# Context load stage: row copies on ScalarE, squares on GpSimd, distances stored step-last

## The edit

The rows 96 to 99 are loaded per unit by the sync queue, and each unit waits for its own four copies. GpSimd squares all five chunks, and ScalarE's squares of the fifth are gone. ScalarE copies the products to `rows_s` (`rows_out`), and takes the squares and the scaling of the slots. `prod` is laid out as [context row, lane, step] instead of [context row, step, lane]: VectorE's stores write consecutive words, and the wave's transposes read words that are 70 apart.

```diff
...
@@ -90,7 +89,7 @@
         ctx_n = sb("ctx_n", [P, B * C, D])
 
         region_x = sb("region_x", [P, B * L])
-        squares = region_x[:, 3536:3536 + 4 * POOL_SQ * D].rearrange("p (r h c d) -> p r h c d", r=2, h=2, d=D)
+        squares = region_x[:, 3536:3536 + 4 * TC * D].rearrange("p (r h c d) -> p r h c d", r=2, h=2, d=D)
         ctx_t = region_x[:, 7072:7072 + RINGC * TN].rearrange("p (r n) -> p r n", n=TN)
         rows_s = region_x[:, 9072:9072 + 2 * TN].rearrange("p (r n) -> p r n", n=TN)
 
@@ -105,7 +104,7 @@
         ht_s = region_x[:, 0:2 * Q * B * SP].rearrange("p (r q n) -> p r q n", r=2, q=Q)
 
         region_d = sb("region_d", [P, STEPS * P])
-        prod = region_d[:, :].rearrange("p (s l) -> p s l", l=P)
+        prod = region_d[:, :].rearrange("p (l s) -> p l s", s=STEPS)
 
         mask = region_d[:, 0:C * B * SP].rearrange("p (c b s) -> p c b s", c=C, b=B)
         under = region_d[:, 7680:7680 + 2 * B * S].rearrange("p (r b s) -> p r b s", r=2, b=B)
@@ -331,9 +329,9 @@
 
         def diagonal(q, c0, c1):
 
-            base = prod[0:N, c0, lane(2 * q, c0):lane(2 * q, c0) + 1]
+            base = prod[0:N, lane(2 * q, c0), c0:c0 + 1]
             return bass.AP(tensor=base.tensor, offset=base.offset,
-                           ap=[list(base.ap[0]), [LPB, 2], [P + 1, c1 - c0], [P, S]])
+                           ap=[list(base.ap[0]), [LPB * STEPS, 2], [STEPS + 1, c1 - c0], [1, S]])
 
         CT_BANKS, PROD_BANKS, TURN_BANKS = (0, 1, 2), (3, 4), (5, 6)
         SMALL_ALL = 16 * 9
@@ -357,10 +355,11 @@
 
             for u in range(UN):
                 t, q = unit(u)
-                for b in (2 * q, 2 * q + 1):
-                    sp.dma_start(ctx_v[0:MAIN, b, TC * t:TC * t + TC, :],
-                                 ctx_in[b, TN * t:TN * t + TN, :].rearrange("(c p) d -> p c d", p=N)[0:MAIN, :, :])\
-                      .then_inc(ctx_part[u], 16)
+                for p0, p1 in ((0, MAIN), (MAIN, N)):
+                    for b in (2 * q, 2 * q + 1):
+                        sp.dma_start(ctx_v[p0:p1, b, TC * t:TC * t + TC, :],
+                                     ctx_in[b, TN * t:TN * t + TN, :].rearrange("(c p) d -> p c d", p=N)[p0:p1, :, :])\
+                          .then_inc(ctx_part[u], 16)
                 if u == 2:
                     sp.dma_start(se_n[:, :, :], slot_embeds.rearrange("e t d -> (e t) d").rearrange("(k p) d -> p k d", p=P))\
                        .then_inc(se_in, 16)
@@ -410,9 +409,9 @@
             g.iota(key_row[:, :], pattern=[[4, N]], base=4 - 4 * N, channel_multiplier=0,
                    allow_small_or_imprecise_dtypes=True).then_inc(consts, 1)
 
-            g.memset(prod[:, 0:C - 1, :], PAD_D2).then_inc(pads, 1)
-            g.memset(prod[:, S:STEPS, :], PAD_D2).then_inc(pads, 1)
-            g.memset(prod[:, C - 1:S, 0:P:LPB], PAD_D2).then_inc(pads, 1)
+            g.memset(prod[:, :, 0:C - 1], PAD_D2).then_inc(pads, 1)
+            g.memset(prod[:, :, S:STEPS], PAD_D2).then_inc(pads, 1)
+            g.memset(prod[:, 0:P:LPB, C - 1:S], PAD_D2).then_inc(pads, 1)
             g.memset(tiny[:, :], TINY).then_inc(pads2, 1)
             g.memset(lane_sel[:, :], 0.0).then_inc(pads, 1)
             pool.wait_ge(pads, 4)
@@ -428,14 +427,12 @@
 
             for u in range(UN):
                 t, q = unit(u)
-                if u == 0:
-                    pool.wait_ge(ctx_rest, 16 * B)
-                pool.wait_ge(ctx_part[u], 32)
+                pool.wait_ge(ctx_part[u], 64)
                 if u >= 1:
                     pool.wait_ge(sq_up, u)
                 if u >= 2:
                     pool.wait_ge(aa_pool, u - 1)
-                rows = ctx_v[0:N, 2 * q:2 * q + 2, TC * t:TC * t + POOL_SQ, :]
+                rows = ctx_v[0:N, 2 * q:2 * q + 2, TC * t:TC * t + TC, :]
                 g.tensor_tensor(squares[0:N, u % 2, :, :, :], rows, rows, ALU.mult).then_inc(sq_up, 1)
 
             pool.wait_ge(dist_ps, ND)
@@ -465,17 +462,11 @@
                 a.activation(xt_s[:, t * P:(t + 1) * P], bank(XT_BANKS[n][t])[:, 0:P], ACT.Copy,
                              scale=scale).then_inc(xt_up, 1)
 
-            for b in range(B):
-                act.dma_start(ctx_v[MAIN:N, b, :, :],
-                              ctx_in[b, :, :].rearrange("(c p) d -> p c d", p=N)[MAIN:N, :, :]).then_inc(ctx_rest, 16)
-
             act.wait_ge(consts, 4)
             for i, scale in enumerate((1.0, TIE, EXIT, -1.0)):
                 a.activation(scaled_i[:, i, :], ident[:, :], ACT.Copy, scale=scale).then_inc(scaled_i_up, 1)
             roots(1, 0)
             roots(1, 1)
-            nsq = [0]
-
             def context_out(u, h):
 
                 t, q = unit(u)
@@ -486,27 +477,38 @@
                 a.activation(ctx_t[:, i % RINGC, :], bank(CT_BANKS[i % 3])[:, 0:TN], ACT.Copy,
                              accum_out=csum_g[:, 2 * q + h, t:t + 1]).then_inc(ctx_up, 1)
 
-            def norms(u):
+            def rows_out(u):
 
                 t, q = unit(u)
-                for h in range(2):
-                    c = TC * t + POOL_SQ
-                    if nsq[0] >= 2:
-                        act.wait_ge(aa_act, nsq[0] - 1)
-                    a.activation(junk_a[0:N, nsq[0] % 2, :], ctx_v[0:N, 2 * q + h, c, :], ACT.Square,
-                                 accum_out=aa_n[0:N, lane(2 * q + h, c):lane(2 * q + h, c) + 1]).then_inc(aa_act, 1)
-                    nsq[0] += 1
-
-            for u in range(UN):
-                context_out(u, 0)
-                context_out(u, 1)
+                act.wait_ge(prod_ps, u + 1)
+                if u == 0:
+                    act.wait_ge(bb_up, TT)
+                if u >= 2:
+                    act.wait_ge(turned_ps, 2 * (u - 1))
+                a.activation(rows_s[:, u % 2, :], bank(PROD_BANKS[u % 2])[:, 0:TN], ACT.Identity,
+                             bias=bb_n[:, q:q + 1]).then_inc(rows_up, 1)
+
+            for u in range(UN + 1):
+                if u < UN:
+                    context_out(u, 0)
+                    context_out(u, 1)
                 if u == 0:
                     act.wait_ge(xt_ps, TT)
                     a.activation(xt_s[:, :], bank(7), ACT.Copy, scale=-2.0).then_inc(xt_up, 2)
-                norms(u)
-                if u == 7:
-                    act.wait_ge(se_sum, 1)
-                    a.activation(se_r[:, :], se_r[:, :], ACT.Sqrt).then_inc(se_root, 1)
+                if u >= 1:
+                    rows_out(u - 1)
+                if u == 5:
+
+                    act.wait_ge(se_in, 16)
+                    for k in range(KS):
+                        a.activation(se_t[:, k * D:(k + 1) * D], se_n[:, k, :], ACT.Square,
+                                     accum_out=se_sq[:, k:k + 1]).then_inc(se_sum, 1)
+                    act.wait_ge(se_sum, KS)
+                    a.activation(se_r[:, :], se_sq[:, :], ACT.Sqrt, scale=1.0 / D).then_inc(se_root, 1)
+                if u == 9:
+                    act.wait_ge(se_inv, 1)
+                    for k in range(KS):
+                        a.activation(se_n[:, k, :], se_n[:, k, :], ACT.Copy, scale=se_r[:, k:k + 1]).then_inc(se_up, 1)
 
             for n in range(WEIGH_LAG + NSP):
                 if n < ND:
@@ -639,10 +641,8 @@
 
                 t, q = unit(u)
                 i = 2 * u + h
-                if i == 0:
-                    pe.wait_ge(ctx_rest, 16 * B)
                 if h == 0:
-                    pe.wait_ge(ctx_part[u], 32)
+                    pe.wait_ge(ctx_part[u], 64)
                 if i >= 3:
                     pe.wait_ge(ctx_up, i - 2)
                 for c in range(TC):
@@ -734,7 +734,7 @@
                         pe.wait_ge(relu_up, n - 2)
                     s0, s1 = DSPANS[n]
                     for s in range(s0, s1):
-                        last = T.transpose(bank(n % 3)[:, (s - s0) * N:(s - s0 + 1) * N], prod[0:N, s, :],
+                        last = T.transpose(bank(n % 3)[:, (s - s0) * N:(s - s0 + 1) * N], prod[0:N, :, s],
                                            ident[0:N, 0:N])
                     last.then_inc(dist_ps, 1)
                 if n == SMALL_AT:
@@ -1030,24 +1030,15 @@
             for t in range(TT):
                 dve.wait_ge(xn_up, t + 1)
                 if t >= 2:
-                    dve.wait_ge(dve_c, done[0] - 1)
-                mark(v.tensor_tensor_reduce(junk_v[:, t % 2, :], xn_s[:, t, :], xn_s[:, t, :], 1.0, 0.0,
-                                            ALU.mult, ALU.add, bb_n[:, t:t + 1]))
-
-            def rows_out(u):
-
-                t, q = unit(u)
-                dve.wait_ge(prod_ps, u + 1)
-                if u >= 2:
-                    dve.wait_ge(turned_ps, 2 * (u - 1))
-                v.tensor_scalar(rows_s[:, u % 2, :], bank(PROD_BANKS[u % 2])[:, 0:TN], bb_n[:, q:q + 1], None,
-                                ALU.add).then_inc(rows_up, 1)
+                    dve.wait_ge(bb_up, t - 1)
```

(37 more changed lines are left out.)

## What the kernel has to compute

```python
def _pairwise_euclidean(a, b):
    aa = jnp.sum(a * a, axis=-1)[:, None]
    bb = jnp.sum(b * b, axis=-1)[None, :]
    return jnp.sqrt(jnp.maximum(aa + bb - 2.0 * a @ b.T, 0.0))

def _align_one(small, large):          # small = context, large = layernorm(x)
    D = _pairwise_euclidean(small, large)
    R = _dtw_cost(D)                   # r = d + min(up, left, diag)
    i_idx, j_idx, valid = _backtrack(R, T_small, T_large)
    return zeros(T_large, d).at[j_idx].add(small[i_idx] * valid)

x = x + tanh(g_xattn[0]) * vmap(_align_one)(ctx_1024, layernorm(x))
x = x + tanh(g_ffn[0])   * soft_moe(layernorm(x), slot_embeds, w1, w2)   # slots are RMS-normalised
x = x + tanh(g_xattn[1]) * (layernorm(x) @ W1.T + sum(ctx_1024) @ W2.T / 1500 + b)
x = x + tanh(g_ffn[1])   * top2_moe(layernorm(x), ...)
```

## Where the time went without the edit

| what | value |
|---|---|
| time, median of 3 runs | 326.54 us (326.25 to 327.37) |
| the profiled execution | 327.1 us, its span 325.3 us |
| busy over the span | PE 223.4 us, DVE 213.9, ACT 143.2, POOL 30.2 |
| first context transpose / first wave transpose | 15.72 us / 59.22 us |
| busy from 30 to 40 us | DVE 9.97, PE 7.25, ACT 5.37, POOL 4.88 us |
| busy from 70 to 80 us (wave) | DVE 10.00, PE 5.81, ACT 5.55 us |
| eviction of a context transpose (L486) | 0.58 us and 0.20 us for its sum |
| five wave transposes (L737), from 72.05 us | 1.04 us |
| issue of the 24 context copies (L361) | 2.31 to 32.8 us |

### Its profile

How to read it: one execution, slowest core, us unless ns; L and a number is a source line. 1 busy time by engine, 2 the same in 40 slices (tenths; PEclk the granted TensorE clock), 3 DMA queues, 4 the chain that set the end, 5 groups by cost and what they waited for, 6 DMA issues and landing times.

```text
span 325.3 us, 4340 instructions
## 1 busy us (share of the span) xinstructions
PE 223.4 (69%) x1315; PEld 141.3 (43%) x1315; DVE 213.9 (66%) x1039; ACT 143.2 (44%) x322; POOL 30.2 (9%) x35
## 2 busy tenths in 40 slices
PE   5099667455556443000008998999999899999996
PEld 5076333432223111000007993623333677777786
DVE  5459999899999996888888776921221452332122
ACT  4077552656655444000021755966455047434430
POOL 6076462000000000000000000000000000000000
PEclk9679997955555555555558999999999769999999
DMA  8999700600000004200000000000000000000000
GB/s 110 149 242 240 164 0 2 226 33 0 4 0 0 1 0 165 93 0 1 0 1 0 2 2 1 2 0 0 2 1 0 2 0 0 2 1 0 2 0 28
DMA packets 17916, 12.01 MB, mean 37 GB/s; under 512 B 1629, under 2 KB 15718, under 8 KB 17894
## 3 DMA queue, kind: packets, MB, share of 16 engines
q1 hardware_dynamic: 17382, 11.50, 15.6%
q10 hardware_dynamic: 512, 0.25, 0.5%
HBM read 11.52 MB, written 0.23 MB: 36 GB/s over the span
## 4 chain that ended last, share of the span: by engine, by line
PE 46%; DVE 40%; issue 5%; DMA 4%; ACT 3%; ACTq 1%; DVEq 0%
PE ps L929 9%; PE ps L916 8%; DVE region_w L1137 7%; DVE xsq_s L1159 6%; DVE xsq_s L1153 5%; PE ps L825 5%; PE ps L836 5%; DMA ctx_n<-in_ctx_dram 4%; PE ps L761 4%; DVE m_s L1130 3%; DVE xsq_s L1152 3%; DVE region_x L1114 3%; DVE region_d L1067 3%; DVE region_w L1127 3%; PE ps L649 2%
## 5 line engine op out<-in xcount | busy, mean ns | idle before, releaser
L750 PE MATMUL ps<-keys_x,ones 128*100 128x344 f32 x4 | 2.6, 802 | 44.5 <-ACT keys_x L549 44.5
L929 PEld LDWEIGHTS ps<-region_w,region_x 128*128 128x128 f32 x256 | 29.6, 192 | 2.2 <-issue 2.0
L618 ACT ACTIVATE region_x<-ps,b_t 128x448 f32<-128x448 f32 x32 | 20.0, 633 | 23.6 <-PE ps L916 21.2
L1137 DVE TENSOR_TENSOR_SCAN region_w<-m_s,region_w 128x100 f32<-128x100 f32 x70 | 29.7, 424 | 1.0 <-ACT region_w L519 0.6
L929 PE MATMUL ps<-region_w,region_x 128*128 128x128 f32 x256 | 29.7, 275 | 0.0
L713 PE MATMUL ps<-region_x,scaled_i 128*128 128x500 bf16 (+2 forms) x15 | 8.3, 553 | 30.3 <-ACT region_x L525 27.8
L595 ACT ACTIVATE region_d<-ps,d_inv 128x512 f32<-128x512 f32 x32 | 20.1, 684 | 16.5 <-PE ps L825 16.5
L916 PE MATMUL ps<-xt_s,region_x 128*128 128x448 f32 x64 | 25.7, 545 | 0.5 <-ACT xt_s L465 0.5
L439 POOL TENSOR_TENSOR region_x<-ctx_n 100x1024 f32<-100x1024 f32 x12 | 22.8, 1901 | 23.2 <-DVE aa_n L1050 13.8
L1159 DVE CUSTOM_DVE_ANT_0 xsq_s<-xsq_s,region_x 128x101 f32<-128x101 f32 x70 | 18.6, 266 | 6.1 <-ACT region_x L536 1.9
L1153 DVE SCALAR_TENSOR_TENSOR xsq_s<-key,keys 128x100 f32<-128x100 f32 x70 | 21.9, 313 | 0.0
(11 more groups left out here) (183 smaller groups left out, 477.8 us busy)
## 6 DMA issues: line engine op xcount, KB each, us to landing
ctx_n<-in_ctx_dram SPq DMA_DIRECT2D x24, 240.0 KB, 6.4
region_x<-in_L_ffn_W_dram SPq DMA_DIRECT2D x1, 2048.0 KB, 9.0
w_s<-in_L_ffn_w_dram SPq DMA_DIRECT2D x2, 256.0 KB, 5.3
se_n<-n_L_ffn_slot_embeds_dram SPq DMA_DIRECT2D x1, 256.0 KB, 8.5
ctx_n<-in_ctx_dram ACTq DMA_DIRECT2D x8, 30.0 KB
x_s<-in_x_dram SPq DMA_DIRECT2D x2, 112.0 KB
out_dram<-x_s SPq DMA_DIRECT2D x4, 56.0 KB
wc_n<-in_L_xattn_W_dram SPq DMA_DIRECT2D x1, 128.0 KB
```

The costliest lines, as they stand in the source:

```text
L929: last = T.matmul(dst, ht_s[:, e % 2, q, t * P:(t + 1) * P], ew2_s[:, e, q, :], start=(q == 0), stop=(q == Q - 1))
L1137: v.tensor_tensor_scan(cost[:, s + 1, 1:R], m_s[:, s % 3, :], cost[:, s + 1, 1:R], cost[:, s + 1, 0:1], ALU.min, ALU.add).then_inc(wave_r, 1)
```

## A guess before measuring

The load stage was taken as bound by a late first unit and slow VectorE: 11 + 32 = 43 us, with pipeline 48 to 49, 10.5 us less than 59.2. Predicted time 316.0 us, between 310.5 and 322.

## Timing with the edit

Change in run time: -4.9%.

| | before | after |
|---|---|---|
| time, median of four | 326.95 us | 311.56 us |
| ratio, 95% interval | | 0.9506 [0.9408, 0.9605] |
| span of the profiled execution | 325.3 us | 307.7 us |
| first context transpose starts | 15.7 us | 7.6 us |
| first store of distances starts | 23.9 us | 18.2 us |

The four executions of after took 309.1, 309.5, 313.6 and 314.0 us; the profiled one is that of 309.5, so its span shows a gain of 17.6 us where the medians show 15.4. The ratio leaves out the execution of 314.0 us, which counts as a slow one.

A forecast was written before the change was run, and what follows sets the result against it.

The forecast's parts named there:

- VectorE set the pace, and relieving it pays until TensorE's 2.5 us per unit: Load stage: VectorE, slowest at 3.21 us per unit, falls to 2.8, or about 2.5 with cheaper stores; TensorE takes 2.5.
- the 6 us that the forecast named: Load stage before: slot work takes VectorE about 6 us once, on top of its 3.21 us per unit.
- The late first unit is a separate cost: Start of the load stage: the first unit, needing only its own 512 KB, starts near 11 us rather than 15.7.
- The chain of the sum: Load stage: start at 11 us, 32 for twelve units, then two units of pipeline, ending at 48 to 49 us.
- 2.7 us per unit: Load stage after: pace taken for each of twelve units, as all engines lie near TensorE's 2.5 us, DMA about level.
- Strided wave transposes don't reach the end: Wave: VectorE bounds five steps at 4.56 us, TensorE needs 2.7, so strided weight loads may more than double without effect.
- The feared four times as long: Wave, the other side: strided transposes take 0.8 us instead of 0.2, TensorE 5.7 per five steps; time about 329 us.
- Consecutive stores: Load stage: if consecutive stores get cheaper, VectorE takes about 2.5 us per unit instead of 2.8.

## Review

### Why the prediction was right, and what it sized wrong

The main cause of the gain is that the load stage ends 14.3 us earlier: the first wave transpose starts at 44.9 us instead of 59.2. Two things make it up, and they add, to within 1.1 us by the runs that had one of them without the other. From the first store of distances to that transpose the stage took 35.3 us before and 26.7 after, 8.6 us less, because VectorE is no longer the slowest engine: 5.5 us of it is the slots' work, which had held up two units. The rest is the pace, 2.72 us per unit on VectorE against TensorE's 2.50, and a shorter end of the stage. And the first store itself came at 18.2 us instead of 23.9, because the first unit no longer waits for the row copies of the whole context. The split of the 8.6 us is read from the traces; no run moved the slots' work alone.

**VectorE set the pace, and relieving it pays until TensorE's 2.5 us per unit: held, but not by the figures given.** The forecast had VectorE at 3.21 us per unit before, the sum of four durations. They overlap: in the trace before, units without slots' work follow each other every 2.72 us, so VectorE was 0.2 us behind TensorE's pace and not 0.7. What made up for that is the slots' work: twice it set the next unit's stores 2.8 us later, 5.5 us in all, near the 6 us that the forecast named, and some 3.2 us of these were two instructions held up by GpSimd's squares (1.98 us instead of 0.28, and 1.82 instead of 0.28). VectorE gave up the row copies (0.73 us each) and the slots' work, and its reduction grew from 1.20 to 1.48 us. With the old load kept and everything else changed, the stage behind the first store took the same 26.7 us, and the kernel 316.5 us. TensorE was then busy for 10.00 of 10 us, and a unit took 2.50 us.

**The late first unit is a separate cost: held, its size was off.** With the new load alone in the kernel before, the first store came 6.7 us earlier, the rest of the stage kept its length (35.5 us), and the time was 318.6 us. The forecast had the first unit start near 11 us; it started at 7.6 (7.3 with the new load alone). Without the eight early copies of row remainders the DMA moved 223 GB/s from 3 to 9 us, against 149 before. Not all of that was kept: the first three units took 10.6 us instead of 3 x 2.5. GpSimd's squares started early enough to hold up VectorE's layer norm, TensorE waited 1.3 us for it, and its granted clock fell to 0.50 at 9.8 us, behind an idle stretch from 8.8 us on. It stayed there until 16.6 us, so that ten context transposes took 1.87 and 1.93 us instead of 1.02 and four products 1.94 instead of 1.06, 2.6 us in all. The chain of the sum was 11 + 12 x 2.7 + 5.4 = 48.8 us; the trace has 7.6 + 10.6 for three units + 8 x 2.5 + 1.0 for the last unit's transposes + 5.7 of pipeline behind them = 44.9.

**2.7 us per unit: too slow.** The forecast added 0.2 us to TensorE's pace because four engines lay close together. They did (VectorE 2.37 us busy, GpSimd 2.32, ScalarE 2 x 0.78 + 0.68 = 2.24), and TensorE still ran without a gap from 20 to 40 us; that the two units of buffering between the engines allow it is an argument, and no run changed them. The last nine units and the pipeline behind them took 3.0 us less than forecast, but the first three units, which it had at 8.1 us, took 2.5 us more than that. That these two nearly cancel is luck. What is left of the 3.9 us between 48.8 and 44.9 is the start, 3.4 us too late: it is the term that made the forecast 10.5 us where the stage gave 14.3.

**Strided wave transposes don't reach the end: held, though they are slower.** At the wave's start, at a granted clock of 1.00, ten of them took 1.59 us after and 1.08 before, and the median of the first 25 weight loads rose from 141 to 243 ns; with the layout alone put back in the new kernel it was 141 again. Deeper in the wave the clock was 0.50 in both traces; there the medians are 226 and 228 ns, and five transposes take 1.04 us either way. The feared four times as long didn't come, and the forecast allowed the weight loads to more than double. It costs no time, as VectorE sets the wave's pace (busy for 10.00 of 10 us from 70 to 80 us in both traces): with the new layout alone, first wave transpose to end took 263.0 us, and 263.1 with the old one and the new load. The Trainium skill (Advanced Engine Details and Errata, Memory Cachelines) says that SBUF accesses that go to another 16-byte line each time pay a penalty. The trace agrees for the weight loads, 280 bytes apart, at the full clock, and for VectorE's stores: 336 elements took 0.73 us with words 512 bytes apart and 0.50 consecutive, with the layout alone changed.

**Consecutive stores: a saving that depends on who is slowest.** In the kernel before, the layout alone took 2.3 us off the stage (322.5 us against 326.0 on the same chip). Taken out of the whole change, it costs only 0.7 us behind the first store, as a unit takes VectorE 2.36 us with the strided stores and 2.11 with consecutive ones, both under TensorE's 2.50.

**Not in the forecast: the clock later on.** The profiled execution is 3.3 us shorter behind the load stage as well. In the trace before, TensorE's granted clock was at 0.50 (1.2 GHz) for some 10 us at the third layer norm, after 1.22 us of work in 2 us; in the trace after, behind the same work, it stayed at 1.00 (2.4 GHz). With dummy products in the two waits ahead of it neither kernel lost the clock there in its one trace, and the medians stood 13.8 us apart (324.7 and 310.9 us), give or take some 2. So of the measured 15.4 us some 14 are the load stage, and the rest can't be told from how the clock happened to fall. Why it falls in some executions, and not in others that did the same work, stays open; the filled kernel before still spread over 3 us.

### What to carry to other kernels

When several engines share a pipeline, list what each takes per unit, and read it from the start of one unit to the start of the next, as durations overlap (2.72 us on VectorE here, where the durations add up to 3.21). Relief of the slowest is worth the distance to the second, here 0.2 us per unit, and what is saved below that (consecutive stores, 0.7 us in all) is nearly lost. Work that is done once within the loop, on the engine that sets the pace, counts in full: here 5.5 us. A first unit that waits for data of all units is a cost of its own, to be added; load per unit even where that means more and smaller copies. Before putting a remaining difference down to the change, compare the granted clock of both traces in the stages that the change doesn't touch.

### What the runs showed of the hardware

**More copies were issued in less time.** The 24 context copies before took 2.3 to 32.8 us to issue, the 48 after (24 of them of 10 KB) 2.3 to 30.7 us. What slowed the load before were the eight early copies of 30 KB, in flight until 15.7 us: here 3 to 9 us before, then after (columns as above, DMA rate last). With the load alone changed the rate was 232 GB/s, and with the old load alone put back in the new kernel 152.

```profile
3.00:9.00 6.00, 3.33 (x16) 3.03 (x15) 3.60 (x7) 3.47 (x6) 3.43 (x10) 1.00 1.19 149
```

```profile
3.00:9.00 6.00, 4.52 (x27) 4.01 (x26) 5.79 (x15) 2.53 (x6) 4.61 (x11) 1.00 1.04 223
```

Only the rate is shown; why those copies slowed the others isn't.

**GpSimd's squares hold up some VectorE instructions whole.** Timeline of both engines after: VectorE's normalisation, 0.34 us when alone, is stretched to the end of the squares of 7.64 to 9.98 us, and a sum of squares, 0.28 us when alone, to 13.09, just past those of 10.61 to 12.95. The reduction at 18.95, which ran beside squares too, kept its 1.48 us.

```profile
7.45 2.60 DVE L1003 TENSOR_SCALAR xn_s<-x_s,mv,fac 128x128 f32<-128x128 f32 x2
7.64 2.34 POOL L436 TENSOR_TENSOR region_x<-ctx_n 100x1280 f32<-100x1280 f32 x1 [1.24 <-DMA ctx_n<-in_ctx_dram]
...
10.61 2.34 POOL L436 TENSOR_TENSOR region_x<-ctx_n 100x1280 f32<-100x1280 f32 x1 [0.63 <-DMA ctx_n<-in_ctx_dram]
10.68 2.41 DVE L1034 CUSTOM_DVE_ANT_0 junk_v<-xn_s 128x128 f32<-128x128 f32 x1
...
18.95 1.48 DVE L1041 TENSOR_REDUCE aa_n<-region_x 100x10 f32<-100x1280 f32 x1
```

The Trainium skill (SBUF — State Buffer, SBUF: two separate sides) describes this as an exclusive lock on a port pair that VectorE and GpSimd share, taken for a whole instruction, and needed by VectorE for its two-port modes or for two SBUF inputs. By that rule, the trace agrees: the instructions that stretched read SBUF alone, one of them with two inputs, while the reduction with its single input and the stores, whose other input is PSUM, ran on. It also moves the start of the stage from one execution to the next: the first store came at 18.2 us in one trace of the new kernel and at 19.3 us in the one with filled gaps, where a second normalisation was held as well.
